# The last tile's output finished by batch on VectorE, and y of the other tiles normalised after z

**Profile.** How to read it: one execution, slowest core, us unless ns; L and a number is a source line. 1 busy time by engine, 2 the same in 40 slices (tenths; PEclk the granted TensorE clock), 3 DMA queues, 4 the chain that set the end, 5 groups by cost and what they waited for, 6 DMA issues and landing times.

```text
span 1956.0 us, 60604 instructions
## 1 busy us (share of the span) xinstructions
PE 1860.4 (95%) x25792; PEld 1485.3 (76%) x25792; DVE 1176.2 (60%) x2608; ACT 548.0 (28%) x1236; POOL 639.9 (33%) x776
## 2 busy tenths in 40 slices
PE   5569999999999999999999999999999999999887
PEld 4348777778777777777778787777777777787776
DVE  3365666566666666666666666666666666665543
ACT  2113232223222232322223222222322222232222
POOL 1112333333333333333333333333333333333333
PEclk8769999999999999999999999999999999999899
DMA  7774444455454445545445545544554544455210
GB/s 231 230 219 122 149 148 137 146 164 157 139 155 137 144 148 163 153 147 155 133 137 160 164 142 157 148 133 138 165 165 140 154 147 133 144 153 154 84 56 23
DMA packets 302896, 287.26 MB, mean 147 GB/s; under 512 B 42720, under 2 KB 252256, under 8 KB 302560
## 3 DMA queue, kind: packets, MB, share of 16 engines
q1 hardware_dynamic: 295312, 265.00, 45.7%
q10 hardware_dynamic: 7312, 18.35, 2.9%
HBM read 152.65 MB, written 139.20 MB: 149 GB/s over the span
## 4 chain that ended last, share of the span: by engine, by line
PE 71%; DVE 13%; DMA 6%; SPq 4%; issue 2%; ACT 2%; ACTq 1%; POOL 0%; POOLq 0%; DVEq 0%
PE gu_acc L774 30%; PE work L755 21%; PE down_acc L786 12%; PE scan_acc L727 4%; DVE x_tok L929 3%; PE scan_acc L744 3%; DVE state L1000 2%; DVE hid L1005 2%; SPq L306 2%; DMA z_scr<-v_rows 2%; DVE stats L915 2%; ACT hid L562 1%; DVE turned L934 1%; SPq L350 1%; SPq L297 1%
## 5 line engine op out<-in xcount | busy, mean ns | idle before, releaser
L496 POOL TENSOR_TENSOR hid_lo<-hid,hid_hi 128x256 fp32r<-128x256 f32 x352 | 262.8, 746 | 651.1 <-ACT hid_hi L572 651.0
L562 ACT ACTIVATE hid<-gu_acc,gate_scale 128x256 f32<-128x256 f32 x343 | 162.4, 474 | 791.9 <-PE gu_acc L774 791.7
L774 PE MATMUL gu_acc<-x_hi,gw 128*128 128x256 f32 x1372 | 375.9, 307 | 8.1 <-DVE hid L1005 2.2
L1005 DVE SCALAR_TENSOR_TENSOR hid<-gu_acc,up_scale,hid 128x256 f32<-128x256 f32 x343 | 165.6, 483 | 324.1 <-ACT hid L562 324.1
L774 PE MATMUL gu_acc<-x_hi,uw 128*128 128x256 f32 x1372 | 340.7, 281 | 0.0
L774 PE MATMUL gu_acc<-x_lo,uw 128*128 128x256 f32 x1372 | 340.3, 281 | 0.0
L774 PE MATMUL gu_acc<-x_lo,gw 128*128 128x256 f32 x1372 | 340.2, 281 | 0.0
L1000 DVE SCALAR_TENSOR_TENSOR state<-scan_acc,half_step,state 128x256 f32<-128x256 f32 x512 | 223.3, 477 | 170.2 <-PE scan_acc L744 165.2
L774 PEld LDWEIGHTS gu_acc<-x_hi,gw 128*128 128x128 f32 x1372 | 258.5, 188 | 44.3 <-DVE hid L1005 17.9
L786 PE MATMUL down_acc<-dw,hid_hi 128*128 128x512 f32 x704 | 282.7, 402 | 2.3 <-POOL hid_lo L496 2.2
L786 PE MATMUL down_acc<-dw,hid_lo 128*128 128x512 f32 x704 | 279.5, 397 | 0.0
(11 more groups left out here) (113 smaller groups left out, 2211.3 us busy)
## 6 DMA issues: line engine op xcount, KB each, us to landing
x_fm<-xT SPq DMA_DIRECT2D x64, 256.0 KB, 3.5
k_scr<-k_tok SPq DMA_DIRECT2D x32, 512.0 KB, 6.4
k_rows<-k_scr SPq DMA_DIRECT2D x512, 32.0 KB, 2.0
z_scr<-v_rows SPq DMA_DIRECT2D x32, 512.0 KB, 3.3
z_tok<-z_scr SPq DMA_DIRECT2D x512, 32.0 KB, 1.8
x_tok<-x SPq DMA_DIRECT2D x32, 512.0 KB, 5.8
out<-x_tok SPq DMA_DIRECT2D x32, 512.0 KB, 3.4
v_rows<-v_scr SPq DMA_DIRECT2D x480, 32.0 KB, 2.0
```

The source lines that it names most:

```text
L496: pool.tensor_tensor(hid_lo[m % RING][:], hid[m % 2][:], hid_hi[m % RING][:].bitcast(F32), ALU.subtract).then_inc(hid_lo_ready, 1)
L562: act.activation(hid[m % 2][:], gu_bank(n, m)[:, 0:TOK], ACT.Silu, scale=gate_scale[:, m:m + 1]).then_inc(silu_done, 1)
L774: mm = pe.matmul(gu_bank(n, m)[:, k * TOK:(k + 1) * TOK], lhsT=w[:, c, m * P:(m + 1) * P].bitcast(dt), rhs=part[:, c].bitcast(dt), start=( ...
L1005: dve.scalar_tensor_tensor(hid[m % 2][:], gu_bank(n, m)[:, TOK:2 * TOK], up_scale[:, m:m + 1], hid[m % 2][:], ALU.mult, ALU.mult).then_inc ...
```

**Starting point.**

- time, median of 3 runs: 1958.92 us (1957.44 to 1959.89)
- profiled execution: 1957.84 us, its span 1956.0 us
- TensorE (PE) busy: 1860.4 us, 95% of the span
- VectorE (DVE) busy: 1176.2 us, 60%
- GpSimd (POOL) busy: 639.9 us, 33%
- ScalarE (ACT) busy: 548.0 us, 28%
- chain that ended last: PE 71%, DVE 13%, DMA 6%, SyncE's queue 4%, ACT 2%
- store of y, 512 KB: 3.4 us from issue to landing, median
- store of one batch of v, 256 KB: 2.2 us from issue to landing, median

**Computes.**

```python
def attn(x):                                  # 16 heads of 32
    k, v = rope(heads(x @ Wk.T)), heads(x @ Wv.T)
    W = eye(32) for each batch and head       # a state that is learned along the sequence
    for each block of 16 tokens:              # lax.scan over 256 blocks
        z = k @ W
        W = W - k.T @ ((z - v) * 2 / (16 * 32))
    return layernorm(z, gamma, beta) @ Wo.T

def ffn(x):                                   # 512 -> 1408 -> 512
    g, u = (x @ gate_w.T) * gate_s, (x @ up_w.T) * up_s
    return ((silu(g) * u) @ down_w.T) * down_s

x = layernorm(x + attn(x))
y = layernorm(x + ffn(x))
```

**Modification.** For the last tile VectorE does the scaling, the residual addition, the statistics and the normalisation, one batch at a time; TensorE signals the first batch's sum by itself, GpSimd takes one inverse root per batch, and each batch has its own store. For all other tiles, VectorE normalises y at slot 1, behind z's normalisation, in place of slot 0.

```diff
--- before.py
+++ after.py
@@ -417,7 +417,11 @@
                     load_v_half1(sc)
                 if within(t):
                     store_v(t, 0)
-                if within(y):
+                if y == LAST:
+                    for b in range(BATCH):
+                        sp.wait_ge(y_ready, 2 * y + b + 1)
+                        sp.dma_start(out[b, rows(y), :], y_tok[:, b, :]).then_inc(out_stored, 16)
+                elif within(y):
                     sp.wait_ge(y_ready, 2 * y + 2)
                     sp.dma_start(out[:, rows(y), :].rearrange("b t f -> t b f"), y_tok[:]).then_inc(out_stored, 16)
                 if within(o) and z_by_dma(o):
@@ -460,7 +464,7 @@
                     load_x_fm(t + 2)
 
             run(tick)
-            sp.wait_ge(out_stored, 16 * NT)
+            sp.wait_ge(out_stored, 16 * (NT + 1))
 
         @block.gpsimd
         def _(pool):
@@ -528,11 +532,16 @@
                         add_bias(o, 1)
                     if within(t + 1) and s == 13:
                         add_rotated(t + 1, 0)
-                    if within(y) and s == 14:
+                    if within(y) and y != LAST and s == 14:
                         add_residual(y, 0)
                         add_residual(y, 1)
-                    if within(y) and s == 15:
+                    if within(y) and y != LAST and s == 15:
                         inverse_root(2, y)
+                    if y == LAST and s == 15:
+                        for b in range(BATCH):
+                            pool.wait_ge(var_done[2], LAST + b + 1)
+                            pool.tensor_tensor(rstd[:, 2, b:b + 1], var_eps[:, 2, b:b + 1], neg_half[:, b:b + 1], ALU.pow
+                                               ).then_inc(rstd_done[2], 1)
                     if t == 2 and s == 13:
 
                         pool.wait_ge(low_half_max, len(PIECES) + 1)
@@ -786,6 +795,8 @@
                         mm = pe.matmul(down_acc[b][:], lhsT=part[m % RING][:, b * P:(b + 1) * P].bitcast(dt),
                                        rhs=dw[:, m, :].bitcast(dt), start=(m == 0 and part is hid_hi),
                                        stop=(m == NM - 1 and part is hid_lo))
+                    if n == LAST and m == NM - 1 and b == 0:
+                        mm.then_inc(down_done, 1)
                 mm.then_inc(down_done, 1)
 
             def project_k(n, b, c0, c1):
@@ -1014,6 +1025,28 @@
                 for b in range(BATCH):
                     dve.tensor_tensor(y_tok[:, b, :], down_acc[b][:], down_scale[:], ALU.mult).then_inc(y_scaled, 1)
 
+            def finish_last():
+
+                dve.wait_ge(out_stored, 16 * LAST)
+                for b in range(BATCH):
+                    dve.wait_ge(down_done, NM * LAST + NM + b)
+                    dve.tensor_tensor(y_tok[:, b, :], down_acc[b][:], down_scale[:], ALU.mult).then_inc(y_scaled, 1)
+                    dve.wait_ge(y_scaled, 2 * LAST + b + 1)
+                    dve.tensor_tensor(y_tok[:, b, :], y_tok[:, b, :], x1_tok[LAST % 2][:, b, :], ALU.add
+                                      ).then_inc(y_added, 1)
+                    dve.wait_ge(y_added, 2 * LAST + b + 1)
+                    stats_of(2, b, y_tok)
+                    dve.wait_ge(stats_done[2], 2 * LAST + b + 1)
+                    dve.memset(spare[:], 0.0)
+                    dve.bn_aggr(moments[:, 2, b, :], stats[:, 2, b, :]).then_inc(moments_done[2], 1)
+                    dve.wait_ge(moments_done[2], 2 * LAST + b + 1)
+                    dve.tensor_scalar(var_eps[:, 2, b:b + 1], moments[:, 2, b, 1:2], LN_EPS, None, ALU.add
+                                      ).then_inc(var_done[2], 1)
+                for b in range(BATCH):
+                    dve.wait_ge(rstd_done[2], LAST + b + 1)
+                    dve.tensor_scalar(y_tok[:, b, :], y_tok[:, b, :], moments[:, 2, b, 0:1], rstd[:, 2, b:b + 1],
+                                      ALU.subtract, ALU.mult).then_inc(y_ready, 1)
+
             def low_zn(n, b):
                 dve.wait_ge(zn_high, 2 * n + b + 1)
                 dve.tensor_tensor(token_blocks(fm[1], b), turned_z(n, b),
@@ -1079,9 +1112,11 @@
                         low_x1(o, 0)
                     if within(o) and s == (13 if o != LAST else 10):
                         low_x1(o, 1)
-                    if within(yd) and s == (13 if t != WITHOUT_SCAN else 11):
+                    if within(yd) and yd != LAST and s == (13 if t != WITHOUT_SCAN else 11):
                         scale_y(yd)
-                    if within(yd) and s == 15:
+                    if yd == LAST and s == 13:
+                        finish_last()
+                    if within(yd) and yd != LAST and s == 15:
                         dve.wait_ge(y_added, 2 * yd + 2)
                         stats_of(2, 0, y_tok)
                         stats_of(2, 1, y_tok)
@@ -1093,12 +1128,12 @@
                         stats_of(0, 0, z_tok)
                         stats_of(0, 1, z_tok)
                         moments_of(0, o)
-                    if within(yn) and s == 0:
-                        normalize(2, yn, 0, y_tok, y_tok, y_ready)
-                        normalize(2, yn, 1, y_tok, y_tok, y_ready)
                     if within(o) and s == (1 if o != LAST else 4):
                         normalize(0, o, 0, z_tok, z_tok, zn_ready)
                         normalize(0, o, 1, z_tok, z_tok, zn_ready)
+                    if within(yn) and yn != LAST and s == 1:
+                        normalize(2, yn, 0, y_tok, y_tok, y_ready)
+                        normalize(2, yn, 1, y_tok, y_tok, y_ready)
                     if within(o) and s == 8:
                         moments_of(1, o)
                     if within(o) and z_by_dma(o) and s == 9:
```

**Outcome.** About level: a run takes 0.45% less time than it did.

The changed kernel takes 1946.68 us, the median of 6 runs (1942.63 to 1956.01), against 1957.58 us (1955.05 to 1959.89, also 6 runs) for the kernel before: a ratio of 0.9955, 95% interval 0.9936 to 0.9973. The profiled execution was the slowest of the six, 1956.01 us with a span of 1954.2 us, so the trace is read tile by tile rather than by its span. From one normalisation of z to that 25 tiles later it took 1711.85 - 276.39 = 1435.46 us, where the kernel before took 1711.01 - 277.35 = 1433.66 us: this one execution gained nothing there, as a few disturbed tiles, told of at the end, took back what the others gained.

What follows compares the result with a forecast made beforehand. TensorE was taken to set the pace through most of the kernel, with everything on the path at the end. 1958.9 - 5.8 (wait for the state) - 1.7 (end) = 1951.4 us; forecast 1951.8 us for possible gaps, range 1948.8 to 1956.2.

Steps and rivals of the forecast that it cites:

- TensorE sets the pace: Through most of the kernel TensorE sets the pace; VectorE matters only where TensorE waits for it.
- The wait is 0.20 us a tile: Middle tiles: TensorE's scan product waits 0.20 us a tile for the state; removing this gives 5.8 us over 29 tiles.
- The state comes 0.9 us earlier: Each tile: with y behind the state update, the state comes some 0.9 us earlier, more than the 0.20 us TensorE waits.
- What follows on VectorE starts when it did: Behind the reordered work, the next err and z's transpose start when they did, as VectorE only exchanges the order.
- The end gains 1.7 us: Last tile: scaling to second normalisation gains 1.0 us, the last store halved to 256 KB an estimated 0.7 us.
- 1958.9 - 5.8 - 1.7 = 1951.4 us: Whole kernel: 1958.9 us less both gains; 1951.8 us was said, as some gaps may reappear, range 1948.8 to 1956.2.
- The strongest way to slower: Later store of y meets z's transpose traffic, awaited by copies to fm: 0.2 us a tile, 1963 us; chance slower 0.04.

**Why the prediction was right in kind and too small.**

The main cause of the gain is TensorE's wait for the scan state. Before, VectorE normalised the old tile's y (1.00 us) ahead of the state update, and in each tile TensorE's next scan product waited for it. With y behind the update that wait is gone and the undisturbed tile falls from 57.27 to 56.97 us. With only this reordering the kernel took 1949.04 us against 1956.88 us, ratio 0.9970, and with only the last tile's part 1954.21 us, ratio 0.9989. With y put between the state update and z, so that z came no sooner, it took 1949.98 us, ratio 0.9968: the early state is what counts.

- *TensorE sets the pace, and VectorE's order counts only where TensorE waits for it.* Right. With 1.28 us of idle statistics put ahead of the state in the changed kernel the tile grew to 57.55 us and the whole to 1964.38 us, though VectorE is busy for only some 60% of the span.

- *The wait is 0.20 us a tile, 5.8 us over 29 tiles.* This is the term that was mis-sized. 0.20 us is the idle time that the profile shows ahead of the product. Without a wait the product starts 0.06 us before the one ahead of it has ended, and that overlap was lost as well. From projection to scan product it is 3.27 us before and 3.00 us after, and the idle time ahead of the weight loads fell from 0.64 to 0.36 us. So it is 0.28 us a tile, and 29 x 0.28 = 8.1 us; with the reordering alone the median fell by 7.8 us. The trace of the kernel before held this already: its weight loads stand idle 0.64 us ahead of the scan product that waits and 0.37 us ahead of one that does not. The Trainium skill, "Perfetto Trace Analysis", section "Identifying the Most-Contended Engine", says that pipelined instructions of TensorE look smaller in the trace, and judges how close TensorE is to its peak by the busy share of the weight loads (beside the share of peak arithmetic) in place of that of the products. No run here tests the busy shares; what differs in these traces is idle time, 0.20 us ahead of the products against 0.28 us on the weight loads.

- *The state comes 0.9 us earlier, more than enough.* Right. In one tile after the change it is done at 1026.17 us (its rows start at 1025.30 us and take 0.87 us) and the product that reads it starts at 1026.87 us, so 0.7 us are to spare.

- *What follows on VectorE starts when it did.* Not quite, and without harm. The three operations, state, z and y, span 1311.62 to 1314.56 us after, 2.94 us, where they spanned 1021.71 to 1024.39 us before, 2.68 us. The next err and z's transpose come about 0.25 us later, counted from the end of z's statistics. With y between state and z the tile was 56.98 us all the same, so z's place was not what counted.

- *The end gains 1.7 us, 1.0 by working batch by batch and 0.7 by the smaller last store.* Right by the two traces: from TensorE's last product to the end it is 8.5 us in place of 10.2 us, 0.9 less up to the last normalisation and 0.8 less behind it. The 0.7 us had not been worked out from a row (the medians of a 512 KB and a 256 KB store, 3.4 and 2.2 us, differ by 1.2). The run with the last tile's part alone gained 2.7 us, and its interval, 0.2 to 4.1 us, holds 1.7 but does not fix it; what the work by batch, VectorE's additions and the split store give singly was not timed. The Trainium skill, "DMA: Bandwidth & Descriptors", section "Anatomy of one DMA", has about 2.0 us fixed and 436 KB per us for a transfer issued by GpSimd; by that the halved store would save an estimated 0.6 us, and the stretch behind the last normalisation, issued by SyncE, fell by 0.8 us.

- *1958.9 - 5.8 - 1.7 = 1951.4 us, with gaps 1951.8, not under 1948.8.* Too high: 1946.68 us was measured. The two terms as measured, 8.1 and 1.7 us, taken from 1957.58 us give 1947.8 us. Against the sum of 1951.4 us, 2.3 us come from the mis-sized wait and 1.3 us from its start, as the kernel before had 1958.92 us in its first three runs and 1957.58 us in six. The remaining 1.1 us lie within the scatter of the changed kernel's runs, 1942.63 to 1956.01 us, which the range had not allowed for.

- *The strongest way to slower: y, ready 0.9 us later, is stored later into the traffic of z's transpose; 0.2 us a tile makes 1963 us.* Two numbers were wrong, and the mechanism was not seen. Behind both the state and z, y is ready 1.9 us later (3.01 us after z's statistics in place of 1.08 us). And 0.2 us over 28 tiles on the sum of 1951.4 us is 1957.0 us; 1963 leaves out the gain of 5.8 us. But SyncE's queue had room: before, the store of y left, behind v's store, a median 2.4 us after y was ready, after the change 0.4 us. The first transposed store of z follows the store of y by 0.54 us before (1025.50 to 1026.04 us) and 0.53 us after (1029.28 to 1029.81 us). In the run with idle statistics ahead of the state, y came later still and its store waited for it in 26 of 29 tiles, and yet TensorE waited only 0.3 us in all for the copies to fm.

**What to carry to other kernels.**

Where an in-order engine feeds the bottleneck engine, put what the bottleneck reads next ahead of what only a store reads; the busy share of the feeding engine, some 60% here, does not tell. Price a short wait of TensorE by start to start, or by the gap ahead of its weight loads with and without the wait, since the idle time ahead of the products leaves out the overlap that a wait destroys (here 0.20 us shown against 0.28 us paid, and 0.48 against 0.57 us with the idle statistics). When such a wait repeats in every tile, a tenth of a microsecond in its size decides whether the sum is right.

**What was not expected of the hardware.**

One execution differs from the next by more than the change's smaller part. In the profiled execution of the changed kernel TensorE stood for 3.1 us in a single tile; the chain that ended last, in that stretch:

```profile
800.01 4.31 DMA zT_scr<-turned
804.31 0.02 issue
804.33 4.19 DMA landed<-zT_scr
808.52 0.02 issue
808.54 0.64 ACT fm L600
...
809.95 2.46 PE work L764 x7
```

z's way through memory took 4.31 us and 4.19 us there, where over the kernel before the medians of these transfers are 2.9 and 4.0 us, and the loads ahead of them in SyncE's queue were late as well (3.45 us for the rows of v, median 2.0 us). Waits for fm add up to 6.3 us in that execution, 2.0 us with the last tile's part alone, 1.3 us with the order alone, 0.5 us before, 0.4 us with y between state and z and 0.3 us with the idle statistics. The later y did not hold up that tile: it was ready at 794.33 us, and its store left at 797.31 us, behind v's store at 796.92 us; in the four other tiles with such waits in that execution y was ready before v's store left as well. What made the transfers late is not shown, and one trace of each doesn't tell whether the change makes such tiles more frequent; that stays open.

The granted clock scatters too: over the 22 runs of the kernel before its mean was 0.975 in the slowest (1960.27 us) and 0.979 and 0.981 in the two fastest (1952.50 and 1952.62 us), and over all 22 a higher clock goes with a shorter time (correlation -0.76). It is not all of the scatter: among the six runs of the changed kernel 0.979 stands beside 1956.01, 1950.75 and 1945.93 us. The two traces differ at both ends. From 0 to 157 us, where TensorE is busy for some 60% of the time, the mean grant was 0.77 before and 0.80 after, and from 1800 us to the end of the span 0.93 and 0.95; between, it is at full speed, 2.4 GHz, in both.
